# Counting edges in 25 spans of 50 destinations with one 500-column matmul per 128 edges, setup in the same block

### Which function is being tuned?

```python
# x: (1250, 1024) f32; src, dst: 21250 int32 edges, sorted by dst (both directions and self loops)
def sage(h, src, dst, deg_inv, W_self, W_neigh, b):
    agg = segment_sum(h[src], dst, num_segments=1250)
    return h @ W_self + (agg * deg_inv[:, None]) @ W_neigh + b
...
x = x + gnn0(layernorm(x), src, dst, ...)    # two sage layers, relu between; deg = edges per dst
x = x + ffn0(layernorm(x), ...)              # 1024x1024 complex product, weight unfolded from factors
x = x + gnn1(layernorm(x), ...)              # attention over the same edges
x = x + moe(layernorm(x), ...)               # 8 experts, 2 per row
```

### What was edited?

Edges are now counted in 25 spans of 50 destinations each, so a destination tile pair has five spans, three of them finished in the even step and two in the odd one. For 128 edges there is one matrix with 500 columns (destination in the span x 10 + source tile) and one with 125 columns (source inside its tile), and one matmul with the second as weights. It yields `by_src` for 50 destinations in one bank; `by_dst` now comes from the transposes. The edge chunks have 256 edges, a loop pass takes two of them, and eight slots hold the compared matrices. Bounds of the spans are found in the same block, with one value per span that packs begin and end. The constants are made once, for this block and the dense one. The first weight's load is issued at the start, ahead of the other work of ScalarE's queue.

```diff
-TILES = 4
-CHUNK = TILES * EDGE_TILE
+GROUPS_OF_CHUNK = 2
+CHUNK = GROUPS_OF_CHUNK * EDGE_TILE
+STEP = 2
+HOTS = STEP * GROUPS_OF_CHUNK
+RING = 2 * HOTS
+WINDOW = 50
+WINDOWS = N // WINDOW
+WQ = WINDOW * T
...
+    WINDOWS_OF = [[0, 1, 2], [3, 4]]
...
+        def window_of(eng, v, q):
+            w = eng.value_load(bounds[0:1, bass.ds(q * 5 + v, 1)], min_val=128, max_val=CHUNKS * 128 + CHUNKS - 1)
+            return w & 127, w >> 7
...
         @block.gpsimd
-            def step(t, u, q):
-...
-                if fixed(t) and t == 1:
-                    for k in range(K):
-                        pool.wait_ge(w_high, k + 1)
-                        pool.tensor_tensor(wl[:, k, :], graph.raw[:, k, :], wh[:, k, :].bitcast(F32), ALU.subtract).then_inc(w_low, 1)
+            for t in range(2):
+                rstd_of(t, t)
+            for k in range(K):
+                pool.wait_ge(w_high, k + 1)
+                pool.tensor_tensor(wl[:, k, :], w_raw[:, k, :], wh[:, k, :].bitcast(F32), ALU.subtract).then_inc(w_low, 1)
             tiles(pool, step)
...
         @block.scalar
-                act.wait_ge(counted_ready, t + 1)
-...
-                for j, (at, n) in enumerate(BANKS):
-                    ins = act.activation(by_dst[u][:, at:at + n], counted[0:P, j, 0:n], ACT.Copy, accum_out=deg_parts[u][:, j:j + 1])
+            def evict(v, q):
+                act.wait_ge(counted_ready, q * 5 + (v + 1))
+                for n, (u, d0, at, dn) in enumerate(PARTS[v]):
+    ...
+                    ins = act.activation(by_src[u][:, :, d0:d0 + dn],
+                                         counted[v % 2][0:P, at * T:(at + dn) * T].rearrange("b (d a) -> b a d", a=T), ACT.Copy)
+                    ins.then_inc(by_src_ready, 1)
...
         @block.vector
-                        dve.tensor_scalar(hot_dst[h][:, :], graph.node[:, bass.ds(t * P, P)],
-                                          graph.dst[:, bass.ds(c * TILES + h, 1)], None, ALU.is_equal)
-                        dve.tensor_scalar(hot_src[h][:, :], graph.node[:, :],
-                                          graph.src[:, bass.ds(c * TILES + h, 1)], None, ALU.is_equal).then_inc(hot_ready, 1)
+                begin, end = window_of(dve, v, q)
+                with dve.Fori(begin, end, STEP) as c:
+                    for h in range(HOTS):
+                        slot = dve.snap((dve.snap(done) & HOTS) + h)
+                        dve.wait_ge(hot_free, dve.snap(done) + (h + 1))
+                        dve.tensor_scalar(hot_column[:, bass.ds(slot, 1), 0:P].rearrange("p o n -> p (o n)"), iota[:, 0:P],
+                                          column_no[:, bass.ds(c * GROUPS_OF_CHUNK + h, 1)], None, ALU.is_equal)
+                        dve.tensor_scalar(hot_row[:, bass.ds(slot, 1), :].rearrange("p o n -> p (o n)"), iota[:, :],
+                                          base[:, bass.ds(q * 5 + v, 1)], row_no[:, bass.ds(c * GROUPS_OF_CHUNK + h, 1)],
+                                          ALU.add, ALU.is_equal).then_inc(hot_ready, 1)
...
         @block.tensor
-                        for j, (at, n) in enumerate(BANKS):
-                            mm = pe.matmul(counted[0:P, j, 0:n], hot_dst[h][:, :], hot_src[h][:, at:at + n],
-                                           start=False, stop=False)
+                        pe.matmul(bank[0:P, 0:WQ], hot_column[:, bass.ds(slot, 1), 0:P].rearrange("p o n -> p (o n)"),
+                                  hot_row[:, bass.ds(slot, 1), :].rearrange("p o n -> p (o n)"),
+                                  start=False, stop=False).then_inc(hot_free, 1)
...
             def step(t, u, q):
-                count(t)
+                count(vs[0], q)
                 if not fixed(t) or t + 1 < T:
                     turn(t + 1, 1 - u)
-                round_of(t, u, 0)
+                if before:
+                    round_of(t - 1, 1 - u, q + (u - 1), 0)
                 products(t, u, 0)
-                round_of(t, u, 1)
+                count(vs[1], q)
+                if before:
+                    round_of(t - 1, 1 - u, q + (u - 1), 1)
                 products(t, u, 1)
-                round_of(t, u, 2)
+                if u == 0:
+                    count(vs[2], q)
+                if before:
+                    round_of(t - 1, 1 - u, q + (u - 1), 2)
+...
+            for r in range(3):
+                round_of(T - 1, 1, T // 2 - 1, r)
```

More of the change, by code:

```diff
@@ L41, in __call__, with __init__ @@
         return t
+class Consts:
+    def __init__(self, nc):
+        place = Map(nc, CONST_AT, "const")
+        self.ident = place("ident", [128, 128])
+        self.square = place("square", [128, 128], mybir.dt.int32)
+        self.power, self.eps = place("power", [P, 1]), place("eps", [P, 1])
 def node_rows(x, t):
@@ L886 @@
 EDGE_TILE = 128
-TILES = 4
-CHUNK = TILES * EDGE_TILE
 EDGES = 21250
+GROUPS_OF_CHUNK = 2
+CHUNK = GROUPS_OF_CHUNK * EDGE_TILE
 CHUNKS = -(-EDGES // CHUNK)
+STEP = 2
+HOTS = STEP * GROUPS_OF_CHUNK
+RING = 2 * HOTS
+COLUMNS = GROUPS_OF_CHUNK * (CHUNKS + STEP)
 NONE = 2047
[L894 to L906, removed]
@@ L909, in prepare_phase @@
-def prepare_phase(nc, name, graph, edges_dst_chunks, edges_src_cols, edges_dst_cols, first_w):
-    sem = lambda s: nc.alloc_semaphore(f"{name}_{s}")
[L918 to L1004, removed]
-            then(dve.tensor_scalar(work[0][:, :, :], chunk_at[:, :, :], float(CHUNKS - 1), None, ALU.subtract), False)
-            then(dve.tensor_scalar(work[1][:, :, :], chunk_at[:, :, :], 1.0, None, ALU.add))
-            then(dve.tensor_tensor(work[2][:, :, :], work[0][:, :, :], work[3][:, :, :], ALU.mult))
-            then(dve.tensor_tensor(work[0][:, :, :], work[1][:, :, :], work[3][:, :, :], ALU.mult), False)
-            then(dve.tensor_reduce(bounds[:, 0, :], work[2][:, :, :], AX.X, ALU.min))
-            then(dve.tensor_reduce(bounds[:, 1, :], work[0][:, :, :], AX.X, ALU.max), False)
-            then(dve.tensor_scalar(bounds[:, 0, :], bounds[:, 0, :], float(CHUNKS - 1), None, ALU.add))
-            then(dve.tensor_scalar(work[0][:, 0, 0:T], bounds[:, 0, :], 1.0, None, ALU.add))
-            then(dve.tensor_tensor(bounds[:, 1, :], bounds[:, 1, :], work[0][:, 0, 0:T], ALU.max))
-            dve.wait_ge(cols_loaded, 32)
-            dve.tensor_copy(graph.src[:, :], src_i[:, :])
-            dve.tensor_copy(graph.dst[:, :], dst_i[:, :])
-            dve.wait_ge(made, 4)
-            dve.tensor_copy(graph.bounds[:, :, :], bounds[:, :, :])
-            dve.tensor_copy(graph.node[:, :], node_i[:, :])
@@ L1038, in count_project_phase @@
         zeros = local("zeros", [128, 128], F16)
-        hot_src = [local(f"hot_src{i}", [128, N], F16) for i in range(TILES)]
-        hot_dst = [local(f"hot_dst{i}", [128, P], F16) for i in range(TILES)]
-        by_dst = [local(f"by_dst{i}", [P, N]) for i in range(2)]
-        by_src = local("by_src", [P, T, P], F32R)
+        hot_row = local("hot_row", [128, RING, WQ], F16)
+        hot_column = local("hot_column", [128, RING, P + 3], F16)
+        by_src = [local(f"by_src{u}", [P, T, P], F32R) for u in range(2)]
@@ new lines, in count_project_phase @@
+        dst = local("dst", [128, COLUMNS])
+        tile_no = [local(f"tile_no{i}", [128, COLUMNS]) for i in range(2)]
+        least, most = local("least", [CHUNKS, 1]), local("most", [CHUNKS, 1])
+        least_row, most_row = local("least_row", [WINDOWS, CHUNKS]), local("most_row", [WINDOWS, CHUNKS])
+        below_last_i, after_first_i = local("below_last_i", [WINDOWS, CHUNKS], I32), local("after_first_i", [WINDOWS, CHUNKS], I32)
+        below_last, after_first = local("below_last", [WINDOWS, CHUNKS]), local("after_first", [WINDOWS, CHUNKS])
@@ new lines, in count_project_phase @@
+        node_i = local("node_i", [WINDOWS, 2], I32)
+        node = local("node", [WINDOWS, 2])
+        begun, inside = local("begun", [WINDOWS, CHUNKS]), local("inside", [WINDOWS, CHUNKS])
+        first_of, last_of = local("first_of", [WINDOWS, CHUNKS]), local("last_of", [WINDOWS, CHUNKS])
+        first, after, last, packed = (local(s, [WINDOWS, 1]) for s in ("first", "after", "last", "packed"))
+        assert local.at <= GL_AT, local.at
+        w_raw = Map(nc, GL_AT + 2 * D * 4 - 2 * D * 4 % -32, name)("w_raw", [128, K, D])
@@ L1058, in count_project_phase @@
+        ident = const.ident
+        counted = [ps(f"counted{b}", [128, 512]) for b in range(2)]
         acc = [ps(f"acc{j}", [128, 512]) for j in range(2)]
         turned = [ps(f"turned{r}", [128, 4, P]) for r in range(2)]
-        count_turned = ps("count_turned", [128, 512])
+        count_turned = [ps(f"count_turned{b}", [128, 512]) for b in range(2)]
         made = sem("made")
+        const_made = sem("const_made")
         consts = sem("consts")
+        chunks_loaded = sem("chunks_loaded")
@@ L1064, in count_project_phase @@
+        cols_loaded = sem("cols_loaded")
+        w_loaded = [sem(f"w_loaded{i}") for i in range(2)]
```

(123 more changed lines are left out.)

219 lines of the change are left out of this document (127 added, 92 removed).

### Where does the old version spend its time?

How to read it: one execution, slowest core, us unless ns; L and a number is a source line. 1 busy time by engine, 2 the same in 40 slices (tenths; PEclk the granted TensorE clock), 3 DMA queues, 4 the chain that set the end, 5 groups by cost and what they waited for, 6 DMA issues and landing times. The chain is left out here.

```text
span 1801.5 us, 24047 instructions
## 1 busy us (share of the span) xinstructions
PE 1584.1 (88%) x7651; PEld 1294.0 (72%) x7652; DVE 760.9 (42%) x1331; ACT 407.3 (23%) x635; POOL 438.8 (24%) x487
## 2 busy tenths in 40 slices
PE   1999999699999989999889999598983399979996
PEld 0676676577777867777668878477762299979995
DVE  7766664200023231000534565478775533353311
ACT  2112211200012121000200211123333044553421
POOL 5000000011114672223322100123333133342322
PEclk9999999899999999999989999799995599999998
DMA  3233332632236444333432310112224175786433
GB/s 122 98 104 95 113 98 81 228 111 101 107 137 232 186 165 146 144 128 131 172 126 86 117 53 31 63 59 109 109 101 151 65 223 147 206 238 190 93 70 81
DMA packets 62882, 226.00 MB, mean 125 GB/s; under 512 B 17403, under 2 KB 18171, under 8 KB 60663
## 3 DMA queue, kind: packets, MB, share of 16 engines
q1 hardware_dynamic: 44832, 159.43, 25.1%
q0 software_dynamic: 9888, 35.67, 8.2%
q10 hardware_dynamic: 8116, 30.29, 5.1%
HBM read 148.40 MB, written 76.98 MB: 125 GB/s over the span
## 5 line engine op out<-in xcount | busy, mean ns | idle before, releaser
L782 PE MATMUL dense_own<-wh,dense_xt 128*125 128x512 f32 x480 | 192.9, 402 | 2.9 <-issue 1.8
L784 PE MATMUL dense_own<-wh,dense_xt 128*125 128x512 f32 x480 | 190.3, 396 | 0.0
L783 PE MATMUL dense_own<-wl,dense_xt 128*125 128x512 f32 x480 | 189.7, 395 | 0.0
L338 PE MATMUL dense_agg<-gh,counts 125*125 125x512 f32 x400 | 160.9, 402 | 22.5 <-DVE gl L726 12.3
L300 DVE TENSOR_TENSOR dense_y<-dense_own,dense_mean 125x512 f32<-125x512 f32 x40 | 25.8, 686 | 326.5 <-PE dense_own L347 326.1
L339 PE MATMUL dense_agg<-gl,counts 125*125 125x512 f32 x400 | 159.7, 399 | 0.0
L1332 PE MATMUL neigh_counted<-graph_hot_src,graph_hot_dst 128*125 128x416 f16 (+1 forms) x612 | 123.2, 356 | 13.9 <-DVE graph_hot_src L1274 13.9
L345 PE MATMUL dense_own<-wh,dense_xt 128*125 128x512 f32 x320 | 127.3, 398 | 4.3 <-DVE wl L142 4.3
L347 PE MATMUL dense_own<-wh,dense_xt 128*125 128x512 f32 x320 | 127.0, 397 | 0.0
L346 PE MATMUL dense_own<-wl,dense_xt 128*125 128x512 f32 x320 | 126.4, 395 | 0.0
L1332 PEld LDWEIGHTS neigh_counted<-graph_hot_src,graph_hot_dst 128*125 128x125 f16 x612 | 76.4, 139 | 59.9 <-DVE graph_hot_src L1274 41.9
(11 more groups left out here) (306 smaller groups left out, 3273.0 us busy)
## 6 DMA issues: line engine op xcount, KB each, us to landing
dense_xt<-xt SPq DMA_DIRECT2D x20, 1000.0 KB, 5.0
expert_up_raw<-in_gate_up_t SPq DMA_DIRECT2D x16, 1056.0 KB, 5.1
counts<-counts_by_src SPq DMA_DIRECT2D x20, 610.4 KB
xt<-neigh_xt SPq DMA_DIRECT2D x10, 1000.0 KB, 10.2
xt<-dense_xt SPq DMA_DIRECT2D x10, 1000.0 KB, 8.8
dense_x<-x SPq DMA_DIRECT2D x20, 500.0 KB
dense_raw<-in_w_self ACTq DMA_DIRECT2D x16, 512.0 KB
expert_down_raw<-in_down_t SPq DMA_DIRECT2D x16, 512.0 KB, 6.4
```

The source lines that it names most:

```text
L338: pe.matmul(d.agg[u][j][0:P, :], d.counts[:, k, :], d.gh[0:P, k, cols], start=k == 0, stop=False)
L782: pe.matmul(d.own[u][j][0:P, :], d.xt[u][:, 0, k, :], d.wh[:, k, cols], start=k == 0, stop=False)
L783: pe.matmul(d.own[u][j][0:P, :], d.xt[u][:, 0, k, :], d.wl[:, k, cols], start=False, stop=False)
L784: return pe.matmul(d.own[u][j][0:P, :], d.xt[u][:, 1, k, :], d.wh[:, k, cols], start=False, stop=k == K - 1)
```

### How fast was the old version?

| | |
|---|---|
| median of 3 runs | 1807.09 us (1807.05 to 1808.42) |
| the profiled execution | 1803.21 us, span 1801.5 us |
| TensorE busy | 1584.1 us (88%) |
| VectorE busy | 760.9 us (42%) |
| ScalarE busy | 407.3 us (23%) |
| GpSimd busy | 438.8 us (24%) |
| stage | 0 to 13 us prepare, 13 to 326 us count and project, then dense, attention, routing, experts |
| TensorE busy from 75 to 290 us | 209.3 of 215 us, granted clock 1.00 |
| TensorE busy from 0 to 50 us | 10.1 of 50 us |

### What did the forecast say?

VectorE (19 to 22 us per tile) and TensorE (19 to 21) were to trade the lead, for a 22.3 us period. 1807 - 44 (tiles) - 21 (start) + 5 (end) = 1747 us, range 1733 to 1772.

### What happened to the run time?

The edit cost 1.9% of the run time.

The kernel became slower: 1840.63 us median of 4 runs (1836.14 to 1843.28) against 1807.07 us (1803.33 to 1808.42) for the kernel before. The ratio is 1.0187, with an interval from 1.0161 to 1.0212. The profiled execution took 1843.28 us with a span of 1841.6 us.

What follows compares the result with a forecast made beforehand.

Steps and rivals of the forecast that it cites:

- 44 us off the tiles: Tiles: the period falls from 27.2 to 22.3 us, saving 9 x 4.9 = 44 us.
- VectorE's other work per tile: Tiles, VectorE beside comparisons: 10.1 us up to the next comparison, some 3 us of it waiting, stays as before.
- VectorE's time per 128 edges: Tiles, VectorE's pair of comparisons: 0.26 + 0.16 = 0.42 us instead of 0.62, making 9.8 us per tile.
- The stops for bounds: Tiles, VectorE: 1.5 more stops for span bounds per tile, about 1.3 us each.
- TensorE's saving: Tiles, TensorE's counting: 4.9 us per tile on groups and 1.1 on opening and closing banks, in place of 12.7.
- The start: Before the first product: earlier split and a first product needing one span instead of a whole tile save 21 us together.
- The split: Start, GpSimd's 19.6 us split: bounds, constants and loads in one block start it about 10 us sooner.
- The end: Block's end: gives back about 5 us, since the last transposes follow the last product.
- The rival: Tiles: 500-column comparison loses fast mode, takes over 1 us; period 37 us, time about 1885 us; chance of slower 0.05.
- the prediction's sum for a tile: Tiles, VectorE: comparisons 9.8 us, other work 10.1 and 1.5 stops of about 1.3 each; 19 to 22 us needed.

### Why was the prediction wrong?

The prediction was 1747 us, faster than the 1807 before; the kernel took 1840.63 us, 1.0187 times the time before. It took 44 us off the tiles and 21 off the start and added 5 at the end. In the profiled executions the tiles got 29.3 us longer, the start 8.8 us shorter and the end 17.4 us longer. First what made the kernel slower, then the rest of the sum:

- **The main cause: the order of GpSimd's queue.** The changed kernel lets GpSimd add up the degree of the tile before and only then work out `rstd`, the reciprocal deviation of the tile after the next. The degree now comes from the transposed pieces, the last of which follows the next tile's products, and `rstd` waits behind it. VectorE stood still for it 40.9 us in 9 waits (8.2 us before), TensorE then waited 58.0 us for comparisons (13.9 before), and its granted clock in the tiles was 0.86 (1.00 before). With nothing but these two jobs exchanged, the kernel took 1810.61 us in place of 1840.63, and the block's tiles 254.7 us in place of 285.45. This is the step that failed: the prediction took VectorE's other work per tile, 10.1 us with "some 3 us of waiting" in it, over from the kernel before ("stays"); the wait for `rstd` alone grew from 0.9 to as much as 7.6 us a tile. It counted the work that the diff removes and adds, and not what each wait in the moved calls now comes after. With the order mended the kernel was still no faster than before, so this step explains the slowdown and not the whole distance to 1747.

- **VectorE's time per 128 edges: the second step that failed, and why nothing was gained.** Estimated at 0.42 us, it was 0.59 to 0.60 inside a loop pass and 0.91 at the step to the next pass, 0.68 on average, against 0.62 before. With 232 groups in place of 204 and 25 spans' bounds to load in place of 10 tiles', VectorE's work did not shrink at all (170.4 us busy in the tiles, 155.2 before). The comparisons were nearly estimated right: the pair came every 0.48 us where nothing else held it, 0.06 us more than forecast for the second operation (500 columns take 0.40 us with two operations and 0.34 with one). What was left out is the register work of the sequencer, which rose from 0.15 to 0.30 us per group because the slot is worked out for each. With the slots' places fixed and only four of them (on top of the exchanged jobs and the comparison with one operation) the pitch was 0.42 us, inside a pass and between passes, and the kernel took 1800.27 us, 0.9965 times the time before; the same kernel with eight places from registers had 1.0040. The stops for bounds, forecast at 1.3 us, took up to 1.7.

- **TensorE's saving.** Its counting was forecast to go from 12.7 us per tile down to 6.0, at the full clock and at 0.21 us for each matmul of 500 columns. Where comparisons lie ready, that price holds:

```profile
148.23 1.87 PE L1332 MATMUL neigh_counted<-neigh_hot_row,neigh_hot_column 128*125 x8
```

  But mostly they came one at a time at VectorE's pace, and a matmul by itself fills at least 0.37 us of the busy time. So the busy time of these matmuls in the tiles fell only from 107.3 to 88.0 us, and that of all TensorE from 246.2 to 235.9. The lower clock level adds to it and is not the main part: at a mean granted clock of 0.96, with the slots' places fixed, they still filled 84.0 us. The rows show the clock low right behind the places where TensorE had waited for comparisons, and it recovered as the waits shrank: 0.86, then 0.90 with the jobs exchanged, then 0.96 with the slots' places fixed.

- **The start.** Forecast 21 us earlier, it was 8.8. The split was to start 10 us sooner and started 1.7 us later, since the edge columns waited behind the 4 MB of weight that the change loads first. With the load held back until the columns are there, and the jobs exchanged, the first product came at 43.9 us, 17.9 earlier than before the change; that is near the forecast. The kernel took 1802.94 us then, by the ratios 6 us less than with the jobs exchanged alone.

- **The end.** Forecast as 5 us longer, it is 17.4 us longer. That transposes follow the last product was seen, but not that the stores changed places with them. The store with dst on partitions has rows of 500 bytes; before, its last one was issued at 305.56, 12 us ahead of the last product's end, and the issue of `deg_inv` took 0.26 us. Now two of them are issued behind the last product, and the issue of `deg_inv` behind the second takes 10 us:

```profile
339.48 0.28 SPq L1044 DMA_DIRECT2D counts_by_dst<-neigh_by_dst  x1
...
350.47 0.28 SPq L1044 DMA_DIRECT2D counts_by_dst<-neigh_by_dst  x1
351.47 10.02 SPq L1068 DMA_DIRECT2D deg_inv<-neigh_deg  x1
```

  Giving the second a buffer of its own left the end at 27.8 us. The DMA answer for 338 to 367 us of the changed kernel is:

```profile
DMA packets 2900, 2.51 MB, mean 86 GB/s; under 512 B 2650, under 2 KB 2650, under 8 KB 2900
```

  That the small packets set this pace was read from the trace and not tried. The Trainium skill's page "DMA: Bandwidth & Descriptors", section "Specifications", says that a transfer below 512 bytes costs a read, a change and a write, and that full speed needs at least that size. The trace agrees as far as it goes: 86 GB/s here, where 267 GB/s ran in the first 17 us; but those were loads and these are mostly stores, and no run gives these stores longer rows.

- **The rival.** The way to slower that the prediction named, a comparison that loses the fast mode and takes over 1 us, did not happen, and it named no other. From 1250 to 500 columns the comparison with one operation went from 0.54 to 0.34 us, 0.27 ns a column. The Trainium skill's page "VectorE: DVE Perf Modes", section "The perf-mode tier table", has 16-bit `tensor_scalar` at four results a cycle; by its 0.96 GHz that is an estimated 0.26 ns a column, and the trace agrees. The second operation costs 0.06 us; at half the measured rate 500 columns would take some 0.13 us more (an estimate), so it leaves the mode alone.

In the profiled executions the sum is -8.8 + 29.3 + 17.4 + 2.2 = 40.1 us, against 33.6 us between the medians. With the order mended the tiles took 254.7 us, where the forecast's own figures (9 periods of 22.3 us and the 11.5 us of the last products) make 212. The 43 us between them fit VectorE's pace. Put the measured 0.68 us in place of 0.42 into the prediction's sum for a tile, and 23.2 groups, 10.1 us of other work and 1.5 stops of 1.3 us make an estimated 27.8 us; the period was 27.0, as (254.7 - 11.5) / 9. Only 11.3 us came back with fixed places; VectorE then waited 42.8 us for one of the four slots. What eight slots with fixed places would give, and how the rest is shared between waits for slots, bounds and the clock, is open.

### What carries over to other kernels?

When a diff moves work between engines, go through every in-order queue and ask for each wait what now comes before it; a cheap instruction that waits for late data holds up the urgent one behind it, here at the price of 30 us for two small jobs in the wrong order. Count the sequencer's register operations as part of an instruction's cost where instructions are as short as here, under half a microsecond: working out a buffer's place for every group ate what comparing fewer columns had saved. And look at what a transfer was hidden behind before its data is produced in another order.

### What did the runs show of the hardware?

- VectorE's sequencer did about 0.30 us of register operations per pair of comparisons (rows of 45 to 99 ns each), and the pair came every 0.58 to 0.60 us, whether its long comparison took 0.34 or 0.40 us, and 0.91 us after the last of a loop's pass. With 0.15 us of them it came every 0.42 us, and the step between passes cost nothing more.
- The weight split on GpSimd (fp32, about 2.4 us each) held the comparisons beside it for 2.3 to 2.7 us each, in the kernels before and after, but for one of 1.01 us; alone a comparison takes 0.25 to 0.54 us. The Trainium skill's page "GPSIMD Engine Reference", in its table of specifications, says that GpSimd shares its SBUF interfaces with VectorE, with contention when VectorE works in a two-port mode or reads two inputs from SBUF. The trace agrees in so far as the subtraction for the transposed rows, which reads one of its inputs from PSUM, kept its 1.25 us beside the split at 31.51; which mode a comparison runs in, the trace does not say.
- A DMA issue in SyncE's queue right behind a store with rows of 500 bytes took 4.7 to 5.2 us, in the kernels before and after, against 0.3 us where 13 us lay between the two. At the end of the block, behind the second such store, the issue of 5 KB took 10.0 us, and 15.4 us where the second store was issued sooner. That the issues wait for the stores to drain is a reading of these rows and was not tested.
- Of 0.17 MB of edge columns issued 0.9 to 1.3 us behind the first of 4 MB of weight, the last landed at 20.2 us; with the weight's load held back they landed at 8.3 us.
